# One-hot comparisons with their table in PSUM, and counting products in units of four over three banks

**Profiler page.** One profiled execution on the slowest core, in us unless ns is written; L12 is line 12 of the kernel. 1 busy time (PEld: TensorE's weight loads), 2 busy tenths in 40 slices (PEclk: granted clock), 3 DMA queues, 4 the chain that ended last, 5 costly groups with the idle time before them and its releaser, 6 DMA issues.

```text
span 8119.0 us, 192080 instructions
## 1 busy us (share of the span) xinstructions
PE 5466.3 (67%) x61437; PEld 4715.8 (58%) x61821; DVE 5172.0 (64%) x11595; ACT 2797.4 (34%) x7685; POOL 3938.4 (49%) x3602
## 2 busy tenths in 40 slices
PE   4666666666666666666666650002699999899998
PEld 4555555555555455555555430002699999899998
DVE  7998888888888788888888738996311111112222
ACT  0126666666666666666666630000000000000000
POOL 2457777777777777777777770004011111011111
PEclk9997777777777777777777755555799999999999
DMA  2114444444444444444444425663499899899898
GB/s 78 38 56 146 146 142 142 143 142 143 142 143 147 137 143 154 141 147 143 144 144 143 144 48 195 249 249 116 188 387 357 338 349 347 319 386 375 347 358 319
DMA packets 1172738, 1618.76 MB, mean 199 GB/s; under 512 B 967948, under 2 KB 1066067, under 8 KB 1071638
## 3 DMA queue, kind: packets, MB, share of 16 engines
q1 hardware_dynamic: 1016534, 1039.00, 37.5%
q10 hardware_dynamic: 39024, 497.40, 15.2%
q0 software_dynamic: 116944, 78.84, 3.8%
HBM read 1048.50 MB, written 567.95 MB: 199 GB/s over the span
## 4 chain that ended last, share of the span: by engine, by line
PE 26%; DMA 26%; DVE 16%; issue 15%; POOL 8%; ACT 5%; SPq 2%; DVEq 1%; ACTq 1%; POOLq 0%
PE ps L949 18%; DMA by_src<-arena,rank 10%; POOL by_src L560 8%; DVE arena L1254 7%; DMA arena<-counts 6%; DVE arena L1066 4%; DMA arena<-comb 4%; DMA arena<-in_edge_attr 3%; ACT arena L643 2%; ACT arena L623 2%; PE ps L836 2%; DMA summed<-arena,dst_to 2%; PE ps L805 1%; PE ps L824 1%; PE ps L859 1%
## 5 line engine op out<-in xcount | busy, mean ns | idle before, releaser
L560 POOL DMA_INDIRECT by_src<-arena,rank x3125 | 3369.8, 1078 | 999.8 <-issue 852.3
L949 PE MATMUL ps<-arena 128*128 128x192 bf16 x24108 | 2053.0, 247 | 114.6 <-DMA arena<-counts 78.5
L949 PEld LDWEIGHTS ps<-arena 128*128 128x128 bf16 x24108 | 2010.9, 99 | 136.4 <-issue 89.3
L1066 DVE TENSOR_TENSOR arena<-col,arena 128x1024 bf16<-128x1024 bf16 (+2 forms) x2621 | 1765.3, 712 | 54.8 <-PE ps L836 51.0
L824 PE MATMUL ps<-arena 128*128 128x98 bf16 x3125 | 758.5, 243 | 1262.0 <-ACT arena L623 1219.8
L643 ACT CAST arena<-ps 128x784 bf16<-128x784 f32 x1968 | 1595.2, 815 | 11.3 <-PE ps L836 0.5
L836 PE MATMUL ps<-arena 128*128 128x98 bf16 x15744 | 1527.1, 243 | 42.4 <-ACT arena L643 26.0
L1066 DVE TENSOR_TENSOR arena<-col_hi,arena 128x784 bf16<-128x784 bf16 (+2 forms) x2621 | 1422.6, 581 | 0.0
L824 PEld LDWEIGHTS ps<-arena 128*128 128x128 bf16 x3125 | 327.0, 105 | 1673.4 <-ACT arena L623 1656.2
L591 POOL DMA_INDIRECT summed<-arena,dst_to x246 | 242.6, 986 | 2176.7 <-DVE arena L1419 2145.0
L1412 DVE TENSOR_REDUCE arena<-ps 128x64 f32<-128x192 f32 x246 | 88.0, 358 | 1793.9 <-PE ps L949 1793.9
(11 more groups left out here) (215 smaller groups left out, 5938.0 us busy)
## 6 DMA issues: line engine op xcount, KB each, us to landing
arena<-counts SPq DMA_DIRECT2D x492, 1568.0 KB, 11.1
counts<-arena ACTq DMA_DIRECT2D x246, 1568.0 KB
running<-arena ACTq DMA_DIRECT2D x25, 4000.0 KB, 14.4
arena<-comb SPq DMA_DIRECT2D x781, 128.0 KB
arena<-by_src SPq DMA_DIRECT2D x25, 2062.5 KB, 16.5
by_src<-arena,rank POOLq DMA_INDIRECT x3125
arena<-in_edge_attr SPq DMA_DIRECT2D x781, 64.0 KB
arena<-dst_rows SPq DMA_DIRECT2D x246, 64.0 KB, 10.0
```

The costliest lines, as they stand in the source:

```text
L560: nc.gpsimd.indirect_dma_start(out=by_src, out_offset=bass.IndirectOffsetOnAxis(ap=rank[r][:, k:k + 1], axis=0), in_=rows[r][:, k, :], in_ ...
L949: mm = nc.tensor.matmul(ps_out[h], half[h][z][:, k, :], ys[q][:, z * HZ + k, :], start=(z == 0 and k == 0), stop=(z == 1 and k == HZ - 1))
L1066: op = V.tensor_tensor(o[:, z * size:(z + 1) * size], columns[:, :, :].unsqueeze(1).to_broadcast([P, size, m, 2]), key(k).rearrange("p (k ...
```

**Timings so far.**

- time, median of three runs (lowest to highest): 8152.15 us (8134.66 to 8173.77)
- the profiled execution's own time, its span: 8120.83 us, 8119.0 us
- busy over the span: TensorE, VectorE, ScalarE, GpSimd: 67%, 64%, 34%, 49%
- in the stretch 800 to 4800 us, busy: TensorE, VectorE, ScalarE, GpSimd: 2632.34, 3198.75, 2496.69, 3118.04 us
- granted TensorE clock in that stretch: 0.73

**Computes.**

```python
def _L0_gnn_ref(x, edge_index, edge_attr, u, batch, W1, b1, W2, b2):
    row = edge_index[0]
    seg_sum = segment_sum(edge_attr, row, num_segments=N)
    seg_max = segment_max(edge_attr, row, num_segments=N)
    cnt = segment_sum(ones, row, num_segments=N)
    seg_mean = seg_sum / maximum(cnt, 1.0)
    seg_max = where(cnt > 0, seg_max, 0.0)
    h = concatenate([seg_sum, seg_max, seg_mean, u[batch]], axis=1)
    return relu(h @ W1 + b1) @ W2 + b2

def _gcn_layer(x, W, b, src, dst, n):        # src, dst with a loop at each node
    norm = dis[s] * dis[d]                   # dis = deg ** -0.5
    return segment_sum((x @ W)[s] * norm[:, None], d, num_segments=n) + b

x = _layernorm(x + _L0_gnn_ref(...))
x = _layernorm(x + _gcn_layer(relu(_gcn_layer(x, ...)), ...))
```

**Change tried.** The table of numbers 0 to 127 (and 1 to 98), each written twice side by side, is built once in PSUM bank 7 by transposes. The comparisons in the main loop read the table from there and the keys from SBUF; other comparisons keep the table in SBUF. Each comparison of the loop, cut into two instructions before, is one instruction now. The counting products go into units of four columns, each in one bank, three banks in turn, where they went into units of eight over two banks, two units in turn. ScalarE copies each unit: 32 copies in a superstep of half the size, for 16. TensorE's and ScalarE's loops take six supersteps in a turn for two, so that the bank of a unit is known when the program is built.

```diff
--- before.py
+++ after.py
@@ -51,9 +51,10 @@
 BLOCKS = -(-(COLS + N - 1) // P)
 EV = 16
 EVS = P // EV
-EH = EV // 2
+EH = EV // 4
 JS = P // EH
 JUNITS = BLOCKS * JS
+TURN = 6
 LAG = BLOCKS - (STEPS - 1) * SW
 LATE = STEPS - 1
 AFTER = [-(-(j + 1) * ST // JS) - 1 for j in range(JS)]
@@ -130,8 +131,11 @@
         ps_tiles = [[bank(4 * k + c) for c in range(4)] for k in range(2)]
         ps_mark = [bank(5 + k, BLOCKS) for k in range(2)]
         ps_keys = [bank(3 + h, P).bitcast(BF16) for h in range(2)]
-        ps_dst = bank(7, P)
-        ps_hist = [ps[:, 2048 + 1024 * h:2048 + 1024 * (h + 1)] for h in range(2)]
+        ps_dst = bank(6, P)
+        ps_cols = bank(7, P + W).bitcast(BF16)
+        cols_lo = ps_cols[:, 0:2 * P].rearrange("p (j e) -> p j e", e=2)
+        cols_hi = ps_cols[:, 2 * P:2 * P + 2 * W].rearrange("p (j e) -> p j e", e=2)
+        ps_hist = [bank(4 + h, EH * W) for h in range(3)]
         HALF = SW * P // 2
         ps_out = [bank(h, YW) for h in range(2)]
         ps_run = bank(2, D)
@@ -194,6 +198,9 @@
         got_dst = [area(22400 + 256 * k, 2 * P)[:, P:2 * P] for k in range(4)]
         masked = areas(23424, 2, 64, P, dt=BF16)
         present = area(23552, P)
+
+
+        numbers = areas(43700, 4, P // 2, P, dt=BF16)
 
 
         keys_t = area(0, BLOCKS, 2, P, dt=BF16)
@@ -341,6 +348,7 @@
         b_attr = [sem(f"b_attr{r}") for r in range(RT)]
         b_scat = [[sem(f"b_scat{r}{k}") for k in range(GT)] for r in range(RT)]
         j_onehot, j_hist, j_evac = sem("j_onehot"), sem("j_hist"), sem("j_evac")
+        j_numbers, j_cols = sem("j_numbers"), sem("j_cols")
         j_out = [sem(f"j_out{h}") for h in range(2)]
         c_in = [sem(f"c_in{h}") for h in range(2)]
         c_out = [sem(f"c_out{h}") for h in range(2)]
@@ -636,14 +644,13 @@
                 nc.scalar.copy(rows[r][:, 0:n, A:ROW].bitcast(BF16),
                                keys[:, :, bass.ds(s * ST + r * GT, n)].rearrange("p k t -> p t k")).then_inc(b_rows, 1)
 
-            def counts_kept(s, e, j):
+            def counts_kept(s, k, j):
+                e = k % 2
                 act.wait_ge(j_hist, s * JS + (j + 1))
                 if j == 0 and not at_start(s):
                     act.wait_ge(j_out[e], (s - e) * 16)
-                nc.scalar.copy(
-                    hist_s[e][:, :, j * EH:(j + 1) * EH].rearrange("p w (k e) -> p w k e", e=4),
-                    ps_hist[j % 2].rearrange("p (k c) -> p k c", c=512)[:, :, 0:4 * W].rearrange(
-                        "p k (e w) -> p w k e", w=W)).then_inc(j_evac, 1)
+                nc.scalar.copy(hist_s[e][:, :, j * EH:(j + 1) * EH],
+                               ps_hist[(k * JS + j) % 3].rearrange("p (e w) -> p w e", w=W)).then_inc(j_evac, 1)
 
             def counts_out(b, h):
                 act.wait_ge(j_evac, b * JS + JS)
@@ -657,7 +664,7 @@
                 nc.scalar.activation(rank[r][:, 0:n], best[r % 2][:, 0:n], ACT.Identity, scale=float(LOW),
                                      bias=less_mark[:, 0:1]).then_inc(b_pos, 1)
 
-            def tiles(s, e, i):
+            def tiles(s, u, i):
                 counted = not isinstance(s, int) or s < BLOCKS
                 for k in range(ST):
                     if not k % GT < members(s, k // GT):
@@ -671,15 +678,19 @@
                     if k % GT == 0:
                         mask_pairs(s, k // GT)
                         key_column(s, k // GT)
-                    if counted and k - 1 in AFTER:
-                        counts_kept(s, e, AFTER.index(k - 1))
+                    if counted:
+                        for j in range(JS):
+                            if AFTER[j] == k - 1:
+                                counts_kept(s, u, j)
                 if counted:
-                    counts_kept(s, e, JS - 1)
-                    counts_out(s, e)
-
-            paired(act, BLOCKS, tiles)
+                    for j in range(JS):
+                        if AFTER[j] == ST - 1:
+                            counts_kept(s, u, j)
+                    counts_out(s, u % 2)
+
+            rounds(act, BLOCKS, TURN, tiles)
             for s in range(BLOCKS, SUPER):
-                tiles(s, s % 2, s // 2)
+                tiles(s, s % TURN, s // TURN)
             for r in range(RT):
                 if members(SUPER - 1, r):
                     rank_out(SUPER - 1, r)
@@ -748,6 +759,10 @@
                     if c % 7 == 6 or c == TC - 1:
                         mm.then_inc(s_turned, 1)
             pe.wait_ge(s_keys, 8)
+            pe.wait_ge(j_numbers, 1)
+            for q, first, n in ((0, 0, P), (1, P, P), (2, 2 * P, P), (3, 3 * P, 2 * W - P)):
+                mm = nc.tensor.transpose(ps_cols[:, first:first + n], numbers[q][0:n, :], ident_b[0:n, 0:n])
+            mm.then_inc(j_cols, 1)
             nc.tensor.matmul(ps_src, zeros_b[:, :], zeros_b[:, 0:W], start=True, stop=False,
                              skip_group_check=True)
 
@@ -826,19 +841,18 @@
                 nc.tensor.matmul(ps_rank[h][:, t * W:(t + 1) * W], lot[h][:, t, :], snap[k % 2], start=False,
                                  stop=False, skip_group_check=True).then_inc(b_looked, 1)
 
-            def pair_counts(s, a):
+            def pair_counts(s, v, a):
                 j, m, u = a // EH, a % EH, a // EV % 2
                 if a % EV == 0:
                     pe.wait_ge(j_onehot, s * EVS + (a // EV + 1))
-                if m == 0 and not (isinstance(s, int) and s * JS + j < 2):
-                    pe.wait_ge(j_evac, s * JS + (j - 1))
-                o = m // 4 * 512 + m % 4 * W
-                mm = nc.tensor.matmul(ps_hist[j % 2][:, o:o + W], hot_lo[u][:, a % EV // 2, :, a % 2],
+                if m == 0 and not (isinstance(s, int) and s * JS + j < 3):
+                    pe.wait_ge(j_evac, s * JS + (j - 2))
+                mm = nc.tensor.matmul(ps_hist[(v * JS + j) % 3][:, m * W:(m + 1) * W], hot_lo[u][:, a % EV // 2, :, a % 2],
                                       hot_hi[u][:, a % EV // 2, :, a % 2], start=True, stop=True)
                 if m == EH - 1:
                     mm.then_inc(j_hist, 1)
 
-            def tiles(s, e, i):
+            def tiles(s, v, i):
                 for k in range(ST):
                     r, t = k // GT, k % GT
                     h, n = r % 2, members(s, k // GT)
@@ -851,7 +865,7 @@
                     look_up(s, k)
                     if not isinstance(s, int) or s < BLOCKS:
                         for a in range(k * P // ST, (k + 1) * P // ST):
-                            pair_counts(s, a)
+                            pair_counts(s, v, a)
                     if t == n - 1:
                         pe.wait_ge(b_masked, s * RT + (r + 1))
                         for q in range(n):
@@ -865,9 +879,9 @@
                             pair_up(s, r + 1)
 
             pair_up(0, 0)
-            paired(pe, BLOCKS, tiles)
+            rounds(pe, BLOCKS, TURN, tiles)
             for s in range(BLOCKS, SUPER):
-                tiles(s, s % 2, s // 2)
+                tiles(s, s % TURN, s // TURN)
             pe.wait_ge(b_picked, GROUPS)
             pe.wait_ge(j_evac, JUNITS)
 
@@ -1015,6 +1029,12 @@
                 op.then_inc(n_chain, 1)
                 dve.wait_ge(n_chain, chain[0])
 
+
+            link(V.tensor_scalar(local_i[:, 0:1], inc_i[:, 0:1], 1, None, ALU.logical_shift_right))
+            link(V.tensor_copy(work[:, 0:1], local_i[:, 0:1]))
+            for q, more in enumerate((0.0, P / 2, 1.0, P / 2 + 1.0)):
+                op = V.tensor_scalar(numbers[q][:, :], zeros_b[:, :], work[:, 0:1], more, ALU.add, ALU.add)
+            op.then_inc(j_numbers, 1)
 
             dve.wait_ge(p_src, 16)
             link(V.tensor_scalar(low_t[0:TP, :, :], src_t[0:TP, :, :], P - 1, None, ALU.bitwise_and))
@@ -1059,9 +1079,9 @@
             V.tensor_copy(dst_flat[0:BLOCKS, :], ps_small[0][0:BLOCKS, :]).then_inc(p_flat, 1)
 
 
-            def hots(to, n, key, parts=1):
+            def hots(to, n, key, parts=1, numbers=(col2, col2_hi)):
                 size = n // parts
-                for k, o, columns, m in ((0, to[0], col2, P), (1, to[1], col2_hi, W)):
+                for k, o, columns, m in ((0, to[0], numbers[0], P), (1, to[1], numbers[1], W)):
                     for z in range(parts):
                         op = V.tensor_tensor(o[:, z * size:(z + 1) * size],
                                              columns[:, :, :].unsqueeze(1).to_broadcast([P, size, m, 2]),
@@ -1070,7 +1090,8 @@
                 return op
 
             def tile_hots(s, c, parts=1):
-                return hots((lo[c], hi[c]), PAIRS, lambda k: keys[:, k, bass.ds(s * ST + FIRST[c], 2 * PAIRS)], parts)
+                return hots((lo[c], hi[c]), PAIRS, lambda k: keys[:, k, bass.ds(s * ST + FIRST[c], 2 * PAIRS)], parts,
+                            (cols_lo, cols_hi))
 
             def count(s, e):
                 if not at_start(s):
@@ -1136,7 +1157,7 @@
             def rank_hots(s, c):
```

(7 more changed lines are left out.)

**Estimate beforehand.** GpSimd's scatters were taken to bound the main loop; of up to 319 us from faster scatters, some 220 us was kept after allowing for the rank chain, giving 7,930 us, range 7,770 to 8,150.

**After the run.** New time over old: 0.9561, so faster.

The changed kernel takes 7814.44 us (median of 4 runs, 7803.09 to 7822.91), the kernel before 8162.96 us (8134.66 to 8206.22) beside it: a ratio of 0.9561, with a 95% interval of 0.9525 to 0.9598. The profiled executions have spans of 8119.0 and 7801.3 us, 317.7 us apart.

The account below looks back on a forecast made before the run.

Parts of the forecast that it names:

- The cause: Main loop: GpSimd's scatters, 1085 ns each, set the pace; VectorE comparisons with two SBUF operands make them wait.
- the relief: Main loop's scatters: 108 ns less each with the table in PSUM, up to 319 us over 123 supersteps of 24.
- The deduction: Main loop: rank chain nearly as long as GpSimd's; ScalarE's copies add about 2 us a superstep; some 220 of 319 kept.
- the chain behind the ranks: Main loop, including ScalarE: claimed nearly as long as GpSimd's own, since ranks released 240 of 2592 scatters.
- The strongest case against it: Main loop's VectorE comparisons lose two elements a cycle: 18.4 us more a superstep, pace near 45, about 9,550 us; chance 0.15.

**Why the prediction was right, and what was mis-sized.**

**The cause, as forecast.** The forecast was 7,930 us in a range of 7,770 to 8,150; the changed kernel took 7814.4 us, 348.5 less than the kernel before, where a gain of some 220 had been forecast. The prediction said that GpSimd's scatters (one indirect DMA for each tile of 128 edges) set the pace of the main loop, that VectorE's comparisons with two operands in SBUF lengthen them, and that the table in PSUM ends this. So it is. With the comparisons cut in two as before, the kernel took 8206.8 us with the table in SBUF and 7821.8 with it in PSUM: 385.0 us less for the place of the table alone. With the comparisons whole, it took 8447.5 us with the table put back into SBUF, and 7814.4 as changed. The mean of the 3125 scatters goes with it: cut, 1095 ns for 961; whole, 1172 for 961; 1078 in the kernel before. From the changed kernel to the one with the table in SBUF and whole comparisons, the scatters' busy time grows by 659.8 us (3662.6 for 3002.8) and the span by 639.3 (8440.6 for 7801.3). Scatters and span move together, which is what an engine that sets the pace looks like.

**How a comparison lengthens a scatter.** A scatter that starts while such a comparison runs ends about 0.83 us after the comparison's end, for an undisturbed length of 0.96: in the kernel before, 1163 of the 1177 scatters over 1 us ended within 30 ns of that. Those that were not held had started in a comparison's first 0.06 us or its last 0.17 us; of the 1109 that started in between, 1108 took over 1 us, and with the table in PSUM none of 1639. The scatter waits, near its start, for the comparison to end. Longer comparisons with two SBUF operands therefore cost more: nearly the same number of scatters is caught (1260 with comparisons cut, 1210 with them whole, of 3125), and each is held 552 ns for 340. The Trainium skill, SBUF — State Buffer, "Who interferes with whom", says that a VectorE instruction with two SBUF inputs contends with a GpSimd instruction that reads SBUF, and one with at most one doesn't; for the comparisons the trace agrees on both. What in the scatter does the reading isn't shown by the runs.

**The size of the relief was a little low.** The sum took 108 ns from each of 2,952 scatters, 319 us, with 977 ns as the floor, the scatter's mean in a stretch where the counting had ended. But the comparisons for the ranks went on in that stretch and still caught some scatters (13 of 126 took over 1 us, the longest 1323 ns). The floor is 961 ns, and all 3125 scatters together gain 367.0 us.

**The deduction was wrong.** The prediction kept only 220 of the 319 us. It read 240 of the 2592 waits, which the profile puts down to a rank, as a sign that the chain behind the ranks is nearly as long as GpSimd's own, and ScalarE's smaller copies lie on that chain. The reading was wrong. ScalarE writes the ranks of four tiles at once, and only the first scatter of such a group can wait for them; yet 187 of the 240 waits stand before a second, third or fourth one; and in the trace of the kernel before they were written at least 7.4 us ahead of the group's first scatter (median 10.3 us, 647 groups). In these lines of its timeline ScalarE has written a group's ranks at 2519.67 us, the group's first scatter starts 9.8 us later, and yet the wait of the second is put down to the rank:

```profile
2519.35 0.32 ACT L657 ACTIVATE rank<-best,less_mark 128x4 int32<-128x4 f32 x1
...
2529.49 0.97 POOL L560 DMA_INDIRECT by_src<-arena,rank  x1 [0.30 <-issue]
2530.76 0.96 POOL L560 DMA_INDIRECT by_src<-arena,rank  x1 [0.30 <-ACT rank L657]
```

So the chain had that much room. In the changed kernel the lead is 0.8 us at the least and 5.5 at the median (626 groups): the chain has come closer, but the idle time ahead of the scatters rose by only 29.7 us in all, not by about 100. The copies themselves cost more than thought: 0.13 us had been put on each pair, a figure that no row gave, and it is 0.18 (2 x 498 for 815 ns), 15.9 us in a superstep for 13.0.

**The strongest case against it did not come.** It had VectorE's comparisons fall to half their rate, for about 9,550 us (its own terms give nearer 9,590). A comparison of 1024 elements takes 683 ns with the table in PSUM and 687 with it in SBUF. The Trainium skill, VectorE: DVE Perf Modes, "The perf-mode tier table", gives a tensor_tensor with any operand in PSUM the rate 1×; for these 2-byte operands the measurement shows otherwise, and agrees with the rule of the same page ("What auto-detection actually checks") that asks for 2-byte elements side by side.

**The other parts.** The comparisons made whole gained nothing that shows (7821.8 us with them cut, in other runs than the 7814.4); without the move to PSUM they lost 241 us (8447.5 for 8206.8 side by side). The units of four alone, with the table in SBUF and comparisons cut, were 0.8% faster than the kernel before beside it (8206.8 for 8274.4 us); why is open. The table in PSUM with the old units of eight wasn't tried: their two pairs of banks leave no bank for the table alone. The granted clock isn't the cause either: of the changed kernel's runs, one at a mean of 0.803 had a span of 7813.1 us, one at 0.838 a span of 7821.1, and the kernel before, profiled at 0.794, 8119.0.

**What to carry to other kernels.**

Where GpSimd issues indirect DMAs back to back and sets the pace, look at the spread of one DMA's length and not only at its mean: here a fixed shortest length (0.96 us) with a tail that ended a fixed time after VectorE's comparisons showed that VectorE held it up. Moving one operand of the two-operand comparisons to a PSUM bank of its own took the tail away at no cost to VectorE (683 for 687 ns); making the same instructions longer while both operands lay in SBUF made it worse. A wait that is always as short as the fixed issue time doesn't tell how much slack the chain behind it has, whatever the profile names as its releaser: see how long before the wait the awaited value was written.

**What the runs showed of the hardware that was not expected.**

- The hold lasts to the end of VectorE's instruction: with whole comparisons and the table in SBUF, a scatter that started at 2515.89 us met a comparison that had begun 0.07 us earlier and ended at 2516.78, and the scatter took 1.72 us for 0.96.
- Two-operand comparisons are not the only ones that hold a scatter: in the changed kernel 51 of the 63 scatters that started in the midst of a tensor_scalar with its tensors in SBUF took over 1 us, and none of 143 in the midst of a tensor_reduce that reads PSUM.
- A bf16 comparison with one operand from PSUM has the rate of one with both in SBUF: 683 for 687 ns at 1024 elements, 1216 for 1221 ns at 2048.
- The kernel before moved by 1.4% from one set of runs to the other (8163.0 and 8274.4 us), while the kernels with the table in PSUM, one in each set, took 7814.4 and 7821.8. Whether the collisions or the chip made that difference wasn't tried.
